# The softmax's first terms, block by block within the maxima stage

### What does this kernel compute?

```python
loop = jnp.arange(N)
src = jnp.concatenate([edge_index[0], loop]); dst = jnp.concatenate([edge_index[1], loop])
h = (x @ W).reshape(N, H, C)                      # H = 4 heads, C = 64
a_src = jnp.einsum('nhc,hc->nh', h, att_src);  a_dst = jnp.einsum('nhc,hc->nh', h, att_dst)
e = leaky_relu(a_src[src] + a_dst[dst], 0.2)
m = segment_max(e, dst);  p = exp(e - m[dst])
denom = segment_sum(p, dst)
out = segment_sum((p / denom[dst])[:, :, None] * h[src], dst)
```

### What does the change do?

The stage `start_softmax` is removed. Its work goes to the end of `find_maxima`, block by block: each block of gathers has a semaphore of its own, VectorE waits for a block, makes its `top` and `z`, ScalarE its exponential, and VectorE multiplies the block's rows one block later.

```diff
+        best_block_in = [st.sem(f"best_block_in{b}") for b in range(NB)]
+        z = st.sbuf("z", [P, NT, H])
+        z_ready, p_ready = st.sem("z_ready"), st.sem("p_ready")
...
             for t in range(NT):
                 pool.indirect_dma_start(a.best[:, t, :], None, a.running_dram.ap(),
                                         bass.IndirectOffsetOnAxis(last_edge_id[:, t:t + 1].bitcast(U32), 0)
-                                        ).then_inc(best_in, 16)
+                                        ).then_inc(best_block_in[t // BT], 16)
...
             in_turns(act, LB, 0, 4, NQ - 1, NQ, bring)
+            for b in range(NB):
+                ts = slice(b * BT, (b + 1) * BT)
+                act.wait_ge(z_ready, b + 1)
+                act.activation(a.sums[:, ts, D:W1H], z[:, ts, :], ACT.Exp).then_inc(p_ready, 1)
...
-            dve.wait_ge(best_in, 16 * NT)
-            o.link(dve.tensor_tensor(a.best[:, :, :], a.best[:, :, :],
-                                     edgeless[:, :, None].to_broadcast([P, NT, H]), ALU.add))
-def start_softmax(nc, a):
...
+            def begin(b):
+                ts = slice(b * BT, (b + 1) * BT)
+                best, source = a.best[:, ts, :], a.sums[:, ts, D:W1H]
+                ad, top, zz = a.attention[:, ts, 0:H], a.attention[:, ts, H:2 * H], z[:, ts, :]
+                dve.wait_ge(best_block_in[b], 16 * BT)
+                o.link(dve.tensor_tensor(best, best, edgeless[:, ts, None].to_broadcast([P, BT, H]), ALU.add))
+                o.link(dve.tensor_tensor(top, best, source, ALU.max))
+                o.mark(dve.tensor_tensor(top, top, ad, ALU.add))
+                o.link(dve.tensor_tensor(zz, source, ad, ALU.add))
+                o.mark(dve.scalar_tensor_tensor(out=top, in0=top, scalar=SLOPE, in1=top, op0=ALU.mult, op1=ALU.max))
+                o.link(dve.scalar_tensor_tensor(out=zz, in0=zz, scalar=SLOPE, in1=zz, op0=ALU.mult, op1=ALU.max))
+                dve.tensor_tensor(zz, zz, top, ALU.subtract).then_inc(z_ready, 1)
+            def weigh_own(b):
+                ts = slice(b * BT, (b + 1) * BT)
+                dve.wait_ge(p_ready, b + 1)
+                for h in range(H):
+                    x = a.sums[:, ts, h * C:(h + 1) * C]
+                    o.mark(dve.tensor_tensor(x, x, a.sums[:, ts, D + h:D + h + 1].to_broadcast([P, BT, C]), ALU.mult))
+            for b in range(NB):
+                begin(b)
+                if b:
+                    weigh_own(b - 1)
+            weigh_own(NB - 1)
             o.wait()
...
             find_maxima(nc, a, aps["src_of_edge"], aps["dst_of_edge"])
-            start_softmax(nc, a)
             attend(nc, a)
```

More of the change, by code:

```diff
@@ L1961, in find_maxima @@
         got_in = [st.sem(f"got_in{i}") for i in range(2)]
-        counts_ready, tails_ready, tail_turned, carried_ready, carry_turned, running_ready, running_stored, best_in, \
+        best_block_in = [st.sem(f"best_block_in{b}") for b in range(NB)]
+        z = st.sbuf("z", [P, NT, H])
+        z_ready, p_ready = st.sem("z_ready"), st.sem("p_ready")
+        counts_ready, tails_ready, tail_turned, carried_ready, carry_turned, running_ready, running_stored, \
             last_ready = (st.sem(n) for n in ("counts_ready", "tails_ready", "tail_turned", "carried_ready",
-                                              "carry_turned", "running_ready", "running_stored", "best_in", "last_ready"))
+                                              "carry_turned", "running_ready", "running_stored", "last_ready"))
         block = st.stack.enter_context(nc.Block())
```

### Where does the old version spend its time?

The page is one execution under the profiler, slowest core; times in us unless marked ns, Lnnn a source line. Parts: engine busy times, 40 slices in busy tenths (PEclk is TensorE's granted clock), DMA queues, the critical chain, the costliest instruction groups (busy, mean ns, idle before and its releaser), DMA issues. The chain is left out here.

```text
span 4183.0 us, 87112 instructions
## 1 busy us (share of the span) xinstructions
PE 3065.5 (73%) x17107; PEld 2429.7 (58%) x17108; DVE 2511.5 (60%) x7218; ACT 1544.4 (37%) x3510; POOL 2411.3 (58%) x2405
## 2 busy tenths in 40 slices
PE   2677666677799975499647962999999999654882
PEld 1444434444577764399546851777777777553882
DVE  5333333333588887455476873666666666785555
ACT  1333333333455543366320001444444444321661
POOL 3777777777344545433205735777777777535441
PEclk6777777777899985699878985999999999855996
DMA  5333333333100003333335641333333333223446
GB/s 189 106 105 105 105 105 104 104 105 104 59 14 14 15 15 109 111 98 96 121 107 146 169 120 33 103 102 102 102 102 103 102 102 102 70 81 121 121 125 215
DMA packets 285538, 419.48 MB, mean 100 GB/s; under 512 B 99996, under 2 KB 200213, under 8 KB 285210
## 3 DMA queue, kind: packets, MB, share of 16 engines
q0 software_dynamic: 102240, 264.04, 22.1%
q1 hardware_dynamic: 161194, 114.53, 9.9%
q10 hardware_dynamic: 22032, 40.12, 3.0%
HBM read 336.67 MB, written 81.49 MB: 100 GB/s over the span
## 5 line engine op out<-in xcount | busy, mean ns | idle before, releaser
L464 POOL DMA_INDIRECT att_rows<-projected,att_picked x782 | 798.0, 1020 | 263.6 <-issue 194.7
L569 PE MATMUL agg_part<-agg_rows,agg_hot 128*128 x1760 | 691.2, 535 | 312.1 <-ACT agg_rows L519 139.1
L464 POOL DMA_INDIRECT agg_rows<-normed,agg_picked x782 | 745.5, 953 | 282.5 <-issue 217.5
L569 PEld LDWEIGHTS agg_part<-agg_rows,agg_hot 128*128 128x128 f32 x1760 | 406.7, 256 | 596.2 <-issue 542.9
L519 ACT ACTIVATE agg_rows<-agg_rows,agg_group_weight 128x256 f32<-128x256 f32 x782 | 354.9, 501 | 667.9 <-DMA agg_rows<-normed,agg_picked 667.9
L541 DVE TENSOR_TENSOR sums<-sums,agg_part 128x257 f32 x440 | 186.5, 424 | 631.2 <-PE agg_part L569 628.7
L2293 ACT ACTIVATE att_source<-att_rows 128x528 f32 x440 | 283.2, 644 | 572.2 <-SPq L2268 456.0
L2389 PE MATMUL att_part<-att_weighted,att_hot 128*128 128x260 f32 x1760 | 489.7, 401 | 1.4 <-DVE att_weighted L2333 1.4
L1502 POOL DMA_INDIRECT results<-mix_experts_result,mix_experts_result_id x220 | 213.3, 969 | 373.3 <-DVE mix_experts_result L1594 339.8
L2372 PEld LDWEIGHTS att_ps_logit<-att_table,att_hot_turned 128*128 128x128 f32 x1760 | 242.7, 190 | 227.8 <-issue 218.2
L2393 PE MATMUL att_ps_warm<-att_warm,att_ident 128*128 128x512 f32 x880 | 361.3, 491 | 0.0
(11 more groups left out here) (371 smaller groups left out, 6449.2 us busy)
## 6 DMA issues: line engine op xcount, KB each, us to landing
maxima_spread<-look ACTq DMA_DIRECT2D x153, 256.0 KB, 3.2
mix_experts_rows<-slots SPq DMA_DIRECT2D x110, 258.0 KB
mix_sum_got<-results SPq DMA_DIRECT2D x28, 896.0 KB
agg_rows<-normed,agg_picked POOLq DMA_INDIRECT x782
att_rows<-projected,att_picked POOLq DMA_INDIRECT x782
projected<-attention_sums SPq DMA_DIRECT2D x7, 910.0 KB
nodes<-x SPq DMA_DIRECT2D x7, 896.0 KB, 13.0
normed<-nodes SPq DMA_DIRECT2D x7, 896.0 KB, 5.6
```

What stands on the lines that cost most here:

```text
L464: pool.indirect_dma_start(rows[:, half * U + u, g, 0:width], None, source, bass.IndirectOffsetOnAxis(picks.picked[:, at, u * GE + g:u * GE ...
L569: last_mm = pe.matmul(part[u % 2][:, :], hot[:, u % HOT, g, :], rows[:, ds(place, 1), g, :].rearrange("p o d -> p (o d)"), start=(g == 0), ...
```

### How fast was the old version?

| | us |
|---|---|
| time, median of 3 (4185.49 to 4188.89) | 4187.16 |
| time of the profiled execution | 4184.77 |
| span of its profile | 4183.0 |
| TensorE busy | 3065.5 (73%) |
| VectorE busy | 2511.5 (60%) |
| GpSimd busy | 2411.3 (58%) |
| ScalarE busy | 1544.4 (37%) |

### Did it help?

New time over old: 0.998, so close to no change.

The changed kernel took 4178.54 us (median of 12 runs), the kernel before 4185.81 (12 runs beside them). The ratio is 0.998, 95% interval 0.9971 to 0.9988: faster by some 8 us, in an interval from 5 to 12. One run of each kernel was slow (4343.02 us before, 7667.24 after), and the ratio leaves these two out.

A forecast was written before the change was run, and what follows sets the result against it. The prediction took GpSimd's gathers, then a serial tail, as the bound: 21.8 us cut to about 10.1 gains 11.7, less 1 us for slower gathers and a few tenths for semaphores, net about 10.7. Forecast 4176.5 us, range 4170 to 4184.

The forecast's parts named there:

- What bounds the kernel there: Maxima stage: only GpSimd works during 49 gathers 1.25 us apart, then everything is serial, 21.8 us behind the last gather.
- A block's work fits into the time of its gathers: Maxima stage: 3.4 us of VectorE's work per block (1.3 small operations, 2.1 products) fit into 8.75 us of gathers.
- One stage end stays, the longer one of 4.6 us: End of the maxima stage: of two stage ends the longer, 4.6 us, stays within about 10.1 us behind the last gather.
- Gathers beside a busy VectorE lose 1 us: Maxima stage: gathers may slow beside VectorE, busy 40% of the time; 1 us allowed, from 1009 ns against 0.94 us.
- The net in the window, 10.7 us: Maxima gathers to attention stage: gain of 11.7 us, less 1 us for slower gathers and a few tenths for semaphores.
- The gain should reach the end: From the attention stage on: it begins behind this barrier with nothing overlapping, so the net of about 10.7 us reaches the end.
- give-back: Attention stage, a later experiment's theory: what stands in front changes how its gathers fall, costing 3 to 4 us of the gain.

### Why was the prediction right, and which of its terms were off?

The main cause of the outcome: most of the 13.43 us of VectorE's products now run while GpSimd's gathers are still going on. The part that stays behind the gathers runs while GpSimd drains. At a stage end each engine has such a drain and then meets the others at a barrier, and the next stage begins when the last of them is there. From the first gather to the attention stage's first transfer the kernel took 84.14 us before and 71.90 after, 12.2 us less. With the two stages merged and nothing split it took 80.03, with the first terms made block by block but the products whole at the end 78.46. So merging gave 4.1 us, the first terms by block 1.6, and the products by block 6.6. The median fell from 4185.81 to 4178.54 us; 4176.5 had been forecast, in a range of 4170 to 4184. That it came so near is in part luck: two of its terms erred in opposite directions, and a median follows the window only to within some 5 us (both below).

- **What bounds the kernel there** (only the gathers, then a serial tail): right. The work that had been serial, 21.8 us behind the last landing, is 6.72 us now.
- **A block's work fits into the time of its gathers** (1.3 us of small operations, on 28 elements each, and 2.1 of products in 8.75): right. They took about 1.2 and 2.22 us, and VectorE still waited 5.8 to 6.0 us for each block from the third on.
- **One stage end stays, the longer one of 4.6 us**: this step failed. The one that stays took 1.16 us. The 4.6 us were no fixed price of that stage end but a wait for GpSimd: its drain ended about 5.5 us behind its last gather's record in all eight traces. Before, VectorE was done 3.7 us ahead of it; now 4.37 us of products cover it. With the products left out VectorE was done early, and the attention stage again waited for the drain: 67.33 us from the first gather, where a short stage end behind VectorE would have given 64.7. The Trainium skill, "Perfetto Trace Analysis", DMA Instruction — SWDGE (GPSIMD), says that such a record ends when the descriptors are written, not when the data have moved. This trace agrees: a record lasts 0.94 us, and its rows land 2.3 us behind the issue.
- **Gathers beside a busy VectorE lose 1 us**: right in kind, too small. They lost 2.79 us (3.2 in a second trace of the changed kernel): in five of the blocks the two gathers that meet the products take 1.1 to 1.3 us each instead of 0.94. With the products left out, or kept to the end, the 49 gathers took 60.0 us again, as before the change. The attention stage's mean of 1009 ns, from which the term was taken, averages over gathers that meet such operations and gathers that don't. The Trainium skill, "GPSIMD Engine Reference", Specifications, has GpSimd share its SBUF interfaces with VectorE and names VectorE instructions with two SBUF inputs as ones that contend. The products have two, and the trace agrees for them; the small operations have two as well, and beside them the gathers stayed at 0.94 to 0.96 us: those that ran at a gather's start were over within 0.14 us of it or had begun less than 0.03 us before it.
- **The net in the window, 10.7 us**: measured 12.2. The two errors have opposite signs, 3.4 us too much for the stage end and 1.8 too little for the gathers.
- **The gain should reach the end**: partly seen. In the first comparison the median fell by 7.3 us, in a second one by 11.0 (4190.02 to 4179.02), for windows 12.2 and 11.8 us shorter. In that second comparison the kernels with the products left out, with the products whole at the end and with the stages merged but nothing split fell by 18.5, 9.6 and 7.1 us, for windows 16.8, 5.7 and 4.1 us shorter; so a median misses the change of its window by up to some 5 us, to either side. The untouched stages of eight profiled runs scatter by more than the difference: the aggregation from 994.9 to 998.7 us, the first routing from 177.7 to 182.0, the attention stage from 1045.5 to 1052.1. Starting the attention stage 10 us later in the changed kernel did not shorten it (1052.1 us), so no give-back there was shown. Whether the changed program has a standing cost of 2 or 3 us outside the window stays open; that kernel with the later start took 1.7 us more than the kernel before, although its window was 1.9 us shorter, but the interval there, from 2.5 us less to 5 us more, holds both.

### What carries over to other kernels?

Before carrying a stage end over at its old price, look which engine's drain ended last: here the wait for GpSimd behind its gathers, 3.7 us, vanished when VectorE had 4.37 us of work to do meanwhile. Work done while gathers run is not free; price it by the gathers that it meets one by one, and by the operation that runs as each of them starts, not by a mean over a stage. And for a change of a few microseconds in a program of four milliseconds, count from the nearest common event in both traces: the windows of two traces of one kernel agree to about 0.4 us, whole runs of the changed kernel, but for one at 7667 us, spread over 6 us.

### What did the runs show of the hardware?

GpSimd's drain behind a row of indirect gathers ended about 5.5 us behind the last gather's record, and 3.9 to 4.2 us behind the moment at which VectorE saw the data land. It was the same whether gathers had been stretched or not.

Four products of 128x448 elements, 2.22 us in all, cost the gathers beside them 0.5 to 0.7 us. Only a part of their length counts, and the traces show which. In them a gather is stretched when an operation of VectorE that reads two operands in SBUF is already running as the gather starts, and it then ends 0.82 us behind the end of that operation. In the changed kernel's maxima stage this holds for both gathers of each block: the first ends 0.81 to 0.82 us behind the first product, whose record is 0.62 us long, the second as far behind the fourth. The attention stage of the kernel before has the same, here with one operation in two positions:

```profile
2605.23 0.68 DVE L2333 TENSOR_TENSOR att_weighted<-att_source,att_weighted 128x512 f32<-128x512 f32 x1
2605.69 1.05 POOL L464 DMA_INDIRECT att_rows<-projected,att_picked  x1 [0.30 <-issue]
...
2607.04 0.95 POOL L464 DMA_INDIRECT att_rows<-projected,att_picked  x1 [0.30 <-issue]
...
2607.27 0.68 DVE L2333 TENSOR_TENSOR att_weighted<-att_source,att_weighted 128x512 f32<-128x512 f32 x1
```

Running as the gather starts, it ends at 2605.91, and the gather 0.83 us later; begun 0.23 us behind the gather's start, it costs the gather nothing. In that trace from 2585 to 2785 us, 60 of 150 gathers took 0.97 us or more, and each of them ended 0.81 to 0.83 us behind such an operation. In 15 others the operation that was running added a tile in PSUM to one in SBUF, and none of these gathers was stretched.
